# A four-layer graph network: biases, prepared weights, normalization order, row buffers and numbering in its node stages

### What does this kernel compute?

```python
edge_index = jnp.stack([src, dst])
x = _layernorm(x + _L0_gnn_ref(x, edge_index, 12500, L0_gnn_W), axis=-1)           # softmax of x[src] @ W per destination, weighted sum
x = _layernorm(x + _L1_gnn_ref(x, src, dst, ...), axis=-1)                           # 4-head attention, then a 256 -> 256 -> 128 MLP
x = _layernorm(x + _L2_gnn_ref(x, edge_index, L2_gnn_W, L2_gnn_b), axis=-1)        # gelu(degree-scaled sum of (x @ W)[src] + b)
x = _layernorm(x + _L3_gnn_ref(x, edge_index, edge_weight, ...), axis=-1)            # below

# L3: hidden = x
edge_inputs = jnp.concatenate([hidden[src], hidden[dst], edge_weight[:, None]], axis=1)
h = jax.nn.gelu(edge_inputs @ We1 + be1, approximate=False)
aggregated = jax.ops.segment_sum(h @ We2 + be2, dst, num_segments=12500)
u = jnp.concatenate([hidden, aggregated], axis=1)
u = jax.nn.gelu(u @ Wu1 + bu1, approximate=False)
return _layernorm(hidden + u @ Wu2 + bu2, gamma, beta)
```

### What was edited?

- The preparation also loads the first table's weights and makes the score vectors.
- The numbering of nodes moves from a block of its own into the first node stage. That stage has five buffers for the rows to be scattered (three before), VectorE takes the transposed rows out of PSUM instead of ScalarE, and scores share a PSUM bank with the table.
- The second node stage loads its weights in another order and begins with the first two.
- The sum pass (third edge stage) loads and prepares the weights of the last two node stages, and stores the degrees as three bfloat16 parts.
- The third node stage adds the bias in the copy out of PSUM; We1 is applied as two products of 128 columns, normalization goes one unit ahead, stores are issued by SP.
- The fourth node stage adds biases as rows of bfloat16 parts. Beta is added to the features in the third stage already.
- Units of the last two node stages go in chunks of 3, 5, 6, 5, 4, 2 (6, 6, 6, 4, 2, 1 before).

```diff
+            @block.tensor
+            def _(e):
+                e.wait_ge(s_wn, 32)
+                for h in range(H):
+                    for k in range(2):
+                        last = e.matmul(pv[:, k * H + h:k * H + h + 1], wnT[:, h, :], a2[:, k, h:h + 1], start=True, stop=True)
+                last.then_inc(s_v, 1)
 
...
+        w = {n: sb(f"w_{n}", shape, dt) for n, shape, dt in (
+            ("we", [P, 2, F], F32), ("be", [P, F], F32), ("bet", [P, F], F32), ("wu", [P, 2, F], F32), ("wu2", [P, F], F32),
+            ("gam", [P, F], F32), ("V", [P, F], F32), ("bu1", [P, 1], F32), ("v9", [9, F], BF16), ("b3", [3, 4, F], BF16),
+            ("one3", [3, P], BF16))}
+        edge_light(nc, sb, "sum", t2_d, big, dict(consts, dn=dn, w=w, a=a), d)
+        node2(nc, sb, big, dinv, w, consts, a, d)
         if stop <= 5:
             return
         edge_light(nc, sb, "mlp", t3_d, big, dict(consts, crow=a["L3_gnn_We1"][2 * F:2 * F + 1, :]), dict(d, dst=bd_d))
...
+                a, wt = c["a"], c["w"]
+                row = lambda n, k: a[n].rearrange("(o f) -> o f", o=1).broadcast_to([k, F])
+                col = lambda n: a[n].rearrange("(p o) -> p o", o=1)
+                e.dma_start(we2[:, :], a["L3_gnn_We2"]).then_inc(s_w, 16)
+                e.dma_start(wt["wu"][:, :, :], a["L3_gnn_Wu1"].rearrange("(k p) j -> p k j", p=P)).then_inc(s_w, 16)
+                e.dma_start(wt["we"][:, :, :], a["L3_gnn_We1"][0:2 * F, :].rearrange("(k p) j -> p k j", p=P)).then_inc(s_w, 16)
+                e.dma_start(wt["wu2"][:, :], a["L3_gnn_Wu2"]).then_inc(s_w, 16)
+                for t, n in ((be2, "L3_gnn_be2"), (betc, "L3_gnn_beta"), (buc, "L3_gnn_bu1")):
+                    e.dma_start(t[:, :], col(n), allow_slow_non_contiguous=True).then_inc(s_w, 16)
+                for t, n, k in ((wt["be"], "L3_gnn_be1", P), (wt["bet"], "L3_gnn_beta", P), (wt["gam"], "L3_gnn_gamma", P),
+                                (bu2, "L3_gnn_bu2", 3), (be3, "L3_gnn_beta", 3)):
+                    e.dma_start(t[:, :], row(n, k)).then_inc(s_w, 16)
+                e.wait_ge(s_pv, 3)
+                e.dma_start(d["deg"], deg[:, :, :]).then_inc(s_dd, 16)
+                e.wait_ge(s_dd, 16)
                 return
...
+                e.wait_ge(s_w, 16 * 12)
+                e.transpose(pw[:, 0, :], we2[:, :], c["ident"][:, :])
+                e.transpose(pw[0:NT, 3, :], c["dn"][:, :, 0], c["ident"][:, :]).then_inc(s_p, 1)
+                e.wait_ge(s_pv, 1)
+                e.matmul(pw[:, 1, :], we2T[:, :], wt["wu"][:, 1, :], start=True, stop=True)
+                e.matmul(pw[0:9, 2, :], be9[:, :], wt["wu"][:, 1, :], start=True, stop=True).then_inc(s_p, 1)
+                e.wait_ge(s_pv, 2)
+                e.matmul(pw[:, 0, 0:1], wt["wu"][:, 0, :], betc[:, :], start=True, stop=True).then_inc(s_p, 1)
 
...
+                wt = c["w"]
+                e.wait_ge(s_w, 16 * 12)
+                e.tensor_copy(be9[:, :], be2[:, :].broadcast_to([P, 9]))
+                e.wait_ge(s_p, 1)
+                e.tensor_copy(we2T[:, :], pw[:, 0, :])
+                e.tensor_copy(degf[:, :], pw[0:NT, 3, :])
+                e.drain().then_inc(s_pv, 1)
...
+                def parts(x, out, n):
+                    for i in range(3):
+                        e.tensor_copy(out[:, i, :], x)
+                        e.drain()
+                        if i < 2:
+                            e.tensor_tensor(x, x, out[:, i, :], ALU.subtract)
+                            e.drain()
+
+                def choose(out, p, m, n):
+                    e.tensor_scalar(out, p[:, 0, :], mask[0:n, m:m + 1], None, ALU.mult)
+                    for i in (1, 2):
+                        e.drain()
+                        e.scalar_tensor_tensor(out, p[:, i, :], mask[0:n, m + i:m + i + 1], out, ALU.mult, ALU.add)
+                    e.drain()
+
+                parts(degf[:, :], deg, NT)
...
+        U4, NX = [P, 4, F], 5
...
+        xs = [s(f"xs{i}", [P, 4, XR]) for i in range(NX)]
...
-            e.dma_start(rb[:, :], d["rb"].rearrange("t o -> o t"), allow_slow_non_contiguous=True).then_inc(s_w, 16)
             for u in range(3):
-                load(e, u)
-            e.dma_start(wn[:, :, :], a["L1_gnn_W_n"].rearrange("h c d -> c h d")).then_inc(s_w, 16)
-            e.dma_start(wnT[:, :, :], a["WnT"]).then_inc(s_w, 16)
-            e.dma_start(a2[:, :, :], a["aT"]).then_inc(s_w, 16)
+                load_x(e, u)
+            e.wait_ge(s_rb, 1)
+            e.dma_start(d["lrn"], lrh[:, :]).then_inc(s_lrn, 16)
+            e.wait_ge(s_lrn, 16)
+            for u in range(3):
+                load_lr(e, u)
             for i in range(UNITS + 3):
...
+                    e.matmul(ph[:, j, 0:H * DH], xT[u % 2][:, j, :], wn[:, :, :].rearrange("p h d -> p (h d)"), start=True, stop=True)
+                    last = e.matmul(ph[:, j, H * DH:H * DH + 2 * H], xT[u % 2][:, j, :], vs[:, :], start=True, stop=True)
                 last.then_inc(s_H, 1)
...
+            e.tensor_copy(cnt[:, :], hist[:, :])
+            e.tensor_scalar(tri[:, :], c["iota"][0:NT, :], c["iotap"][0:NT, 0:1], None, ALU.is_gt)
+            e.tensor_scalar(node[:, :], c["iotap"][0:NT, 0:1].broadcast_to([NT, P]), float(P), None, ALU.mult)
+            e.drain()
+            e.tensor_scalar(ne[:, :], cnt[:, :], 1.0, None, ALU.min)
+            e.tensor_tensor(node[:, :], node[:, :], c["iota"][0:NT, :], ALU.add)
+            e.drain()
+            e.tensor_tensor_scan(cum[:, :], ne[:, :], ne[:, :], 0.0, ALU.add, ALU.max)
+            e.drain().then_inc(s_c, 1)
+            e.tensor_tensor(local[:, :], cum[:, :], ne[:, :], ALU.mult)
+            e.drain()
+            e.tensor_scalar(lrh[:, :], local[:, :], -1.0, None, ALU.add)
...
+            def numbered():
+
+                e.wait_ge(s_pos, 2)
+                e.tensor_copy(degn[:, :], pt[:, 0, 0:NT])
+                e.tensor_copy(grank[:, :], pt[:, 1, 0:NT])
+                e.tensor_copy(gnode[:, :], pt[:, 2, 0:NT])
+                e.drain().then_inc(s_map, 1)
+
+            def bring(u):
+
+                n = unit(u)[1]
+                e.wait_ge(s_A, u + 1)
+                if u >= 2:
+                    e.wait_ge(s_E, u - 1)
+                e.tensor_copy(Ar[u % 2][:, 0:n, :], pa[:, 0:n, :]).then_inc(s_Ar, 1)
...
-            for u in range(3):
+            e.dma_start(dn[:, :, :], d["xp"][0:NP, F + 6:F + 8].rearrange("(t p) k -> p t k", p=P)).then_inc(s_dn, 16)
+            e.dma_start(w2[:, :, :], a["L1_gnn_mlp_W2"].rearrange("(k p) j -> p k j", p=P)).then_inc(s_w2, 16)
+            load(e, 0)
+            e.dma_start(b2[:, :], a["L1_gnn_mlp_b2"].rearrange("(o f) -> o f", o=1).broadcast_to([P, F])).then_inc(s_w2, 16)
+            e.dma_start(wg[:, :], a["L2_gnn_W"]).then_inc(s_w2, 16)
+            e.dma_start(bg[:, :], a["L2_gnn_b"].rearrange("(o f) -> o f", o=1).broadcast_to([P, F])).then_inc(s_w2, 16)
+            for u in (1, 2):
                 load(e, u)
-            e.dma_start(b2[:, :], a["L1_gnn_mlp_b2"].rearrange("(o f) -> o f", o=1).broadcast_to([P, F])).then_inc(s_w, 16)
-            e.dma_start(wg[:, :], a["L2_gnn_W"]).then_inc(s_w, 16)
-            e.dma_start(bg[:, :], a["L2_gnn_b"].rearrange("(o f) -> o f", o=1).broadcast_to([P, F])).then_inc(s_w, 16)
...
-CHUNKS = [range(k, k + n) for k, n in ((0, 6), (6, 6), (12, 6), (18, 4), (22, 2), (24, 1))]
+CHUNKS = [range(k, k + n) for k, n in ((0, 3), (3, 5), (8, 6), (14, 5), (19, 4), (23, 2))]
...
-                for h in range(0, n, 2):
-                    o = pg[2 * (u % 2) + h // 2]
-                    e.matmul(o[:, :, :, :].rearrange("p t k f -> p (t k f)"), c["ones"][0:1, :],
-                             be[:, :, :].rearrange("o t f -> o (t f)"), start=True, stop=False)
-                    for j in range(2):
-                        last = e.matmul(o[:, j, :, :].rearrange("p k f -> p (k f)"), xT[u % 2][:, h + j, :],
-                                        we[:, :, :].rearrange("p k f -> p (k f)"), start=False, stop=(j == 1))
+                for j in range(n):
+                    for k, o in enumerate((pga, pgb)):
+                        last = e.matmul(o[u % 2][:, j, :], xT[u % 2][:, j, :], w["we"][:, k, :], start=True, stop=True)
...
-            for new, old in flow(1):
-                for k in range(max(len(new), len(old) + 1)):
-                    if k < len(new):
-                        turn_acc(new[k])
-                    if k < len(old):
-                        turn(old[k])
-                    if 1 <= k <= len(old):
-                        table(old[k - 1])
+            for k, (new, old) in enumerate(flow(1)):
+                for i in range(max(len(new), len(old) + 1)):
+                    if i < len(old):
+                        turn(old[i])
+                    if i < len(new):
+                        turn_acc(new[i])
+                    if 1 <= i <= len(old):
+                        table(old[i - 1])
...
+                if len(old):
```

(155 more changed lines are left out.)

239 lines of the change are left out of this document (106 added, 133 removed).

### Where does the old version spend its time?

One profiled execution on the slowest core, in us unless ns is written; L12 is line 12 of the kernel. 1 busy time (PEld: TensorE's weight loads), 2 busy tenths in 40 slices (PEclk: granted clock), 3 DMA queues, 4 the chain that ended last, 5 costly groups with the idle time before them and its releaser, 6 DMA issues. The chain is left out here.

```text
span 9299.4 us, 109438 instructions
## 1 busy us (share of the span) xinstructions
PE 5317.7 (57%) x27590; PEld 4147.1 (45%) x27590; DVE 5398.1 (58%) x12869; ACT 1908.3 (21%) x6458; POOL 6166.1 (66%) x6505
## 2 busy tenths in 40 slices
PE   0255555555556666666765545454566666666666
PEld 0244433444445555555553333333334555555553
DVE  2477777777477777777642222222224777777765
ACT  0000000000445556565530000000021111111115
POOL 0777777773477777777337777777703777777764
PEclk9866666666788888888875555555556777777777
DMA  3222222221455555555321111111113444444430
GB/s 74 53 54 54 54 54 54 54 54 37 128 125 124 122 123 124 124 124 123 82 85 53 53 53 53 53 53 53 57 55 90 120 119 119 119 119 119 119 104 28
DMA packets 878070, 781.77 MB, mean 84 GB/s; under 512 B 381110, under 2 KB 732815, under 8 KB 877083
## 3 DMA queue, kind: packets, MB, share of 16 engines
q0 software_dynamic: 231344, 530.60, 21.4%
q1 hardware_dynamic: 620240, 231.33, 10.2%
q10 hardware_dynamic: 25888, 12.85, 0.5%
HBM read 713.45 MB, written 60.69 MB: 83 GB/s over the span
## 5 line engine op out<-in xcount | busy, mean ns | idle before, releaser
L675 POOL DMA_INDIRECT rows_h<-t_d,idx x3126 | 2991.5, 957 | 1202.4 <-issue 939.7
L805 PE MATMUL pn_h<-S_h,rows_h 128*128 128x128 f32 x9378 | 1823.5, 340 | 678.2 <-DVE lo_h L1001 456.3
L805 PEld LDWEIGHTS pn_h<-S_h,rows_h 128*128 128x128 f32 x9378 | 1566.2, 235 | 992.6 <-issue 946.1
L415 POOL DMA_INDIRECT rows_mlp<-t_d,idx x1563 | 1478.7, 946 | 516.6 <-issue 475.8
L415 POOL DMA_INDIRECT rows_sum<-t_d,idx x1563 | 1474.6, 943 | 506.6 <-issue 475.7
L454 PE MATMUL pn_sum<-S_sum,rows_sum 128*128 128x128 f32 x3126 | 809.1, 440 | 977.2 <-DMA rows_sum<-t_d,idx 977.2
L454 PEld LDWEIGHTS pn_sum<-S_sum,rows_sum 128*128 128x128 f32 x3126 | 695.9, 328 | 1246.0 <-issue 1246.0
L713 ACT ACTIVATE rows_h<-rows_h,wc_h 128x64 f32<-128x64 f32 x4688 | 1134.0, 333 | 9.8
L521 DVE TENSOR_TENSOR big<-big,pn_sum 128x512 f32 x391 | 269.0, 688 | 1451.7 <-PE pn_sum L454 1451.7
L439 PE MATMUL pre_mlp<-dw_mlp,ST_mlp 128*128 128x128 f32 x3126 | 583.0, 345 | 738.1 <-DVE ST_mlp L54 725.9
L439 PEld LDWEIGHTS pre_mlp<-dw_mlp,ST_mlp 128*128 128x128 f32 x3126 | 501.2, 244 | 815.0 <-issue 815.0
(11 more groups left out here) (306 smaller groups left out, 7552.4 us busy)
## 6 DMA issues: line engine op xcount, KB each, us to landing
dw_mlp<-bd_d SPq DMA_DIRECT2D x1563, 64.0 KB
rows_h<-t_d,idx POOLq DMA_INDIRECT x3126, 2.5
lrb_h<-lrrow_d SPq DMA_DIRECT2D x196, 128.0 KB
lrb_mlp<-lrrow_d SPq DMA_DIRECT2D x98, 256.0 KB
dw_h<-xp_d SPq DMA_DIRECT2D x1563, 3.0 KB
rows_sum<-t_d,idx POOLq DMA_INDIRECT x1563
rows_mlp<-t_d,idx POOLq DMA_INDIRECT x1563
t_d<-n_tab SPq DMA_DIRECT2D x24, 522.0 KB, 3.4
```

Of the source, the lines that this page charges most:

```text
L415: e.indirect_dma_start(rows[:, g % NR, j, :], None, table, bass.IndirectOffsetOnAxis(ap=idx[:, b, t:t + 1].bitcast(I32), axis=0)).then_inc ...
L675: e.indirect_dma_start(rows[:, g % NR, j, :], None, table, bass.IndirectOffsetOnAxis(ap=idx[:, b16, t:t + 1].bitcast(I32), axis=0)).then_i ...
L805: last = e.matmul(pn[g % 2][:, k, bass.ds(r0, P)], rows[:, g % NR, j, k * P:(k + 1) * P], S[:, g % NS, j, :], start=False, stop=last_tile)
```

### How long did it take before?

| what | before |
|---|---|
| median of 3 runs (lowest to highest) | 9309.37 us (9299.23 to 9311.28) |
| the profiled execution: its time, its span | 9301.27 us, 9299.4 us |
| busy: PE, DVE, ACT, POOL | 5317.7, 5398.1, 1908.3, 6166.1 us |
| first node stage: its first DMA issue, first of the edge stage after it | 2290.57, 2533.40 us |
| a first and a late scatter of it | 2326.10, 2518.82 us |
| ScalarE's wait for weights at its start | 46.2 us |
| second node stage: first DMA issue, first gather of the edge stage after it | 4584.06, 4775.03 us |
| third node stage: first DMA issue, first of the edge stage after it | 6731.40, 7089.22 us |
| granted clock of TensorE, 2325 to 2530, 6775 to 7010, 9047 to 9147, 9147 to 9299 us | 0.77, 0.52, 0.83, 0.70 |
| first output scatter of the fourth node stage, end of the span | 9147.51, 9299.4 us |
| one bfloat16 matmul of 512 columns in an edge stage (L795, of the page) | 446 ns |

### What did the forecast say?

GpSimd's gathers pace the four edge stages, hardly touched; the node stages between them count in full. Gains of 120 + 40 + 15 + 42 + 3 = 220 us give 9089 us, between 9035 and 9160.

### What happened to the run time?

The kernel now needs 3.6% less time.

The changed kernel takes 8969.88 us (median of 4 runs, 8967.46 to 8971.75), the kernel before 9310.33 us (median of 4). The ratio is 0.9635, with a 95% interval of 0.9619 to 0.9652: about 340 us less. The forecast was 9089 us, 9035 to 9160, so the gain lies beyond the range, one and a half times the 220 us forecast.

What follows compares the result with a forecast made beforehand.

Steps and rivals of the forecast that it cites:

- About 7 us of TensorE a unit are left: Third node stage: TensorE work left per unit after the change; stage put at 235 us, 120 us less.
- the bias products were worth their whole duration: Third node stage: nothing runs beside it, so taking out the bias products, 4.2 us a unit, counts in full.
- five row buffers: First node stage: ScalarE's wait for scatters shrinks, pace goes from some 8.3 us a unit to 6.7, gaining 40 us.
- the joined numbering and earlier weights: Before the first node stage: removes a barrier, a memory round trip and a 46 us wait, some 15 us on the path.
- 42 forecast: Last node stage: gain in us from bfloat16 bias products, an earlier output scatter and weights that are ready.
- the output scatter: Last node stage: idled 118.9 us for ScalarE, can begin after 8 units and not 12; part of 42 us.
- 22 forecast: Last node stage: bias products of 30.1 and 29.4 us in float32 take 22 us in bfloat16.
- Weight preparation hides in the sum pass: Sum pass: preparing weights there hides behind the gathers, so no time is added.
- the forecast's way to a slower end: Sum pass: weight preparation holds it back beyond eight groups of gathers, new waits eat the gains, 9340 us; slower 0.01.
- the 3 forecast: Second node stage: a gain of 3 us.

### Why was the forecast right in its direction and too small?

**The main cause.** The third node stage, between the sum pass and the fourth edge stage, went from 357.8 to 158.8 us; that is 199 of the 330 us by which the profiled execution became shorter. (A unit is four tiles of 128 nodes; units go in chunks; the table products are those with We1, the table copy takes them out of PSUM.) Two parts of the change carry 160.8 of the 199 us, in about equal shares. With only the old order put back (normalization right before its transposes, behind the table copy of the unit before) the stage took 227.4 us, 68.6 more. With only the biases put back on TensorE as one-row float32 products it took 232.0 us, 73.2 more. With both put back it took 319.6 us, 160.8 more. Each loss includes the granted clock of TensorE, which was 0.75 in the changed stage and 0.65, 0.63 and 0.60 in these three. The other 38 us belong to neither part, and what brought them stays open; the shorter chunks did not, for with the old chunks put back alone the stage took 157.6 us. TensorE's busy time in the stage fell from 245.8 to 89.7 us.

**The step that failed: "About 7 us of TensorE a unit are left".** The forecast took TensorE for the engine that sets the pace after the change too, at 7 us a unit, 175 us for 25 units and 60 us for starts and ends. TensorE was busy for 89.7 us, 3.6 us a unit, and VectorE became the engine that sets the pace: 4.2 us a unit where new and old units pass side by side in a chunk, with its operations following each other without a gap, and 103.8 us in all. (7 - 4.2) times 25 is 70 of the 76 us by which the stage was forecast too long; the 55 us beyond VectorE's 103.8 are near the 60 us allowed for starts and ends. Two things made the term too large. The remaining work was priced too high: the rows of before give 4.1 us of table products a unit (70.6 us over 17 units) and 1.1 us for each of two sets of transposes, 6.3 us, and the forecast put 7. The trace after shows 5.1 us at the lower clock (eight pairs of table products 0.43 us apart, 3.4 us, and two sets of transposes of 0.85 us from start to start), because operations overlap and because two products of 128 columns take 0.86 us a tile where one of 256 took 1.00. And the granted clock did not stay: it was 0.51 before, close to the lower level (1.2 of 2.4 GHz), and 0.75 after.

**How much of it is the clock.** Two units of the changed trace, one at each level, give an estimate. At the lower level two instructions of table products start 0.43 us after the two before them, at the upper 0.23 us; four transposes take 0.85 or 0.43 us to the next start. A unit of eight such pairs and two sets of transposes is 5.1 us of TensorE at the lower level and 2.7 us at the upper. Had the clock stayed at the lower level, TensorE would have set a pace of 5.1 instead of VectorE's 4.2 us, some 23 us for the stage. By this estimate most of the 199 us would have come all the same; no run held the clock fixed.

**That the bias products were worth their whole duration** held, near enough: put back alone they took 71.6 us of TensorE, and the stage lost 73.2, though the other products also slowed down then, by 20 us of TensorE, with the clock. Products of one row by 512 columns took 101.5 us in the stage before for 98 instructions, 1.04 us each, twice the 0.52 us of the table products of 256 columns over all 128 rows (101.7 us for 196). The number of rows saved nothing. By the Trainium skill, page "TensorE: Matmul & The Clock Gate", section "Why this matters for your kernels", a single product over 32 rows takes the same time as one over 128; the trace agrees, with 2.0 ns a column for one row as for 128.

**First node stage: right cause, gain too small.** The forecast gave five row buffers 40 us, by a pace of 6.7 us a unit after 8.3, and 15 us to the joined numbering and earlier weights. From the first to the last scatter the stage took 129.6 us after 196.5, 5.3 us a unit after 8.1 (97 scatters, four to a unit): 67 us. GpSimd sets that pace: four scatters of 0.97 us with 0.30 us between them are 5.1 us. What was mis-sized, 6.7 for 5.3 us, is the pace at which four nearly full engines would hold each other up; they hardly did. That the buffers were the right cause, the kernel before shows with four in place of three and nothing else changed: it took 9237.12 us, and its scatters 134.6 us. The earlier start gave 18 us (from the last histogram product to the first scatter 48.9 before, 30.9 after). The new order cannot do without the buffers, though: the changed kernel with three took 9126.75 us, and its first node stage 325.4 us where the old one took 256.2.

**Last stage: right sum, a wrong reason in it.** 43.0 us were gained, 42 forecast. The forecast gave part of it to the output scatter, which can begin after 8 units instead of 12. With the old chunks put back the first scatter waited 23 us longer, but the stage grew by 4.7 us only and the kernel took 8968.23 us, no more than with the new chunks. So that reason is worth some 4.7 us here, and that the sum came out right is in part luck. The bias products did shrink as forecast, from 59.5 to 19.9 us (22 forecast). How the other 38 us divide among these products, the weights that are ready and VectorE's addition that went to the stage before was not taken apart.

**The rest held.** Weight preparation hides in the sum pass (1956.4 us before, 1956.7 after), so the forecast's way to a slower end did not come about. The second node stage gained 4.5 us for the 3 forecast.

### What carries over to other kernels?

Where an engine in order waits for a second one inside a loop, take the loop apart into what it computes and what it waits for: here the removed work and the removed wait were worth 73 and 69 us, and either alone leaves more than half of the 199 us unexplained. After such a cut price every engine again by the distance between its starts, for the pace can go to another one, as it went here from TensorE to VectorE. Size a ring of buffers by how many units lie in the loop that frees them; one buffer more was worth 62 us, and a reordering that put one more step into that loop made the stage with three buffers longer than before, 325.4 us after 256.2.

### What did the runs show of the hardware?

- The granted clock of TensorE did not follow its busy share in this stage. It was 0.51 where TensorE was busy for 245.8 of 358 us, 0.63 with 181.8 of 232, 0.65 with 116.9 of 228, and 0.75 with 89.7 of 158. With order and biases put back it was 0.60 with 215.3 of 319. In the middle of the stage before, TensorE worked for some 10 us and then waited 3.49 us, unit after unit (6886.29 to 6899.76 us), at a granted clock of 0.52. In the changed kernel it stood still for 5.7 to 12.6 us before it transposed the first normalized unit of each of the first five chunks, and each time its products ran at the lower level at first and at the upper one later in the chunk. What decided between the levels was not settled.
- A bfloat16 product over 9 rows and 512 columns took 0.40 us (402 ns), one over 3 rows 0.39 us, in a stage with a granted clock of 0.89 at first and 0.71 later: one instruction each, where the float32 products of 512 columns are two.
